# State-space mixer: GpSimd works on three units at a time, and TensorE adds the first and last parts of y in PSUM

## What was changed

GpSimd's product by C covers the three units of a group (A, A, B) in one instruction, with the last of the 8 groups split into two units and one. The first group's product is written straight into y's accumulator, which is now 128x3x512; the groups 1 to 6 are added, three units in one instruction. TensorE sums, in PSUM in the banks G that the experts used, the skip term (x_conv times a diagonal of D), the accumulator and the last group's products, with float32 matmuls by the identity: in slots 21, 22, 23 and in slot 0 of the next chunk, there ahead of turn1. VectorE takes y from PSUM. Of states two groups of three are kept. ScalarE's copies y_init, zs_copy and y1_copy go; the copy of xc goes to the banks F, behind the embedding of a later chunk. The remainder for the B and C rows is held in PSUM, and the weights' tiles cwg lie in the tensor work.

```diff
+        hs = [sb(f"hs{i}", [P, 3, CH]) for i in range(2)]
+        hc = sb("hc", [P, 3, CH])
+        d_diag = sb("d_diag", [P, 2, P])
...
-        ya = [sb(f"ya{i}", [P, 2 * CH]) for i in range(2)]
+        ya = sb("ya", [P, 3, CH])
...
+            def y_skip(c, par, post):
+
+                if post:
+                    pe.wait_ge(s_eg_ready, c * EX)
...
+                mm(y_a, d_diag[:, 0, :], xc[par][:, A], start=True, stop=False, skip_group_check=True)
+                mm(y_b, d_diag[:, 1, :], xc[par][:, B], start=True, stop=False, skip_group_check=True)
+
+            def y_sums(c):
+
+                pe.wait_ge(s_y_added, (c + 1) * N_ADD)
+                add_up([(y_a, ya[:, 0, :]), (y_a, ya[:, 1, :]), (y_b, ya[:, 2, 0:HALF]), (y_b, ya[:, 2, HALF:])],
+                       ident[:])
+
+            def y_last_pair(c):
+
+                pe.wait_ge(s_hc_ready, product_of(c, NG - 1) - 1)
+                add_up([(y_a, hc[:, 0, :]), (y_a, hc[:, 1, :])], ident[:], stop=True)
+
+            def y_last(c):
+
+                pe.wait_ge(s_hc_ready, product_of(c, NG - 1))
+                add_up([(y_b, hc[:, 2, 0:HALF]), (y_b, hc[:, 2, HALF:])], ident[:], stop=True).then_inc(s_y_done, 1)
...
+                    if post and u == 0:
+                        y_last(i - 1)
                     for slot in slots_of(u, post):
                         misc(slot, i, par, post, pre)
...
+                    if u == Y_AT["skip"]:
+                        y_skip(i, par, post)
+                    if u == Y_AT["sums"]:
+                        y_sums(i)
+                    if u == Y_AT["last_pair"]:
+                        y_last_pair(i)
...
-                wait(dve, s_hc_ready, c * NU + u - H_RING + 1)
+                group, j = divmod(u, 3)
+                if j == 0:
+                    wait(dve, s_hc_ready, product_two_back(c, group))
...
-                dve.wait_ge(s_y_added, (c + 1) * NU)
-                dve.wait_ge(s_zs_copied, c + 1)
-                v.tensor_tensor(yg[:, A], ya[par][:, A], zh[:, A], ALU.mult).then_inc(s_yg_ready, 1)
-                dve.wait_ge(s_y1_copied, c + 1)
-                v.tensor_tensor(yb[:], ya[par][:, CH:CH + HALF], G[1][:, HALF:2 * HALF], ALU.add).then_inc(s_yb_ready, 1)
-                dve.wait_ge(s_yb_ready, c + 1)
-                v.tensor_tensor(yg[:, B], yb[:], zh[:, B], ALU.mult).then_inc(s_yg_ready, 1)
+                dve.wait_ge(s_y_done, c + 1)
+                v.tensor_tensor(yg[:, A], zs[par][:, A], G[0], ALU.mult).then_inc(s_yg_ready, 1)
+                v.tensor_tensor(yg[:, B], zs[par][:, B], G[1][:, 0:HALF], ALU.mult).then_inc(s_yg_ready, 1)
...
+            def times_c(c, g, j0, j1):
+
+                pool.wait_ge(s_h_ready, c * NU + 3 * g + j1)
+                slot = g % G_RING
+                if j0 == 0:
+                    pool.wait_ge(s_c_group[slot], 48 * (c * (NG // G_RING) + g // G_RING + 1))
+                if g <= 1:
+                    wait(pool, s_y_done, c)
+                else:
+                    pool.wait_ge(s_y_added, c * N_ADD + g - 1)
+                dst = ya if g == 0 else hc
+                nc.gpsimd.tensor_tensor(dst[:, j0:j1, :], hs[g % 2][:, j0:j1, :], cg[slot][:, j0:j1, :], ALU.mult)\
+                    .then_inc(s_hc_ready, 1)
+
+            def add_y(c, g):
+
+                pool.wait_ge(s_hc_ready, product_of(c, g))
+                wait(pool, s_y_added, c * N_ADD + g - 1)
+                nc.gpsimd.tensor_tensor(ya[:], ya[:], hc[:], ALU.add).then_inc(s_y_added, 1)
+
+            def mixer_sums(c, u):
+
+                g, j = divmod(u, 3)
+                if j == 0 and 1 <= g - 1 <= N_ADD:
+                    add_y(c, g - 1)
+                if j == 2 and g < NG - 1:
+                    times_c(c, g, 0, 3)
+                if j == 1 and g == NG - 1:
+                    times_c(c, g, 0, 2)
+                if j == 2 and g == NG - 1:
+                    times_c(c, g, 2, 3)
```

More of the change, by code:

```diff
@@ L58 @@
 NU = len(UNITS)
-A_RING, H_RING, Y_RING, B_RING, G_RING = 3, 3, 2, 2, 2
+A_RING, B_RING, G_RING = 3, 2, 2
 NG = N // 2
+N_PROD = NG + 1
+N_ADD = NG - 2
 W_RING = 2
@@ L74 @@
              turn_cw=11, embed=(19, 20))
+Y_AT = dict(skip=21, sums=22, last_pair=23)
 ACT_AT = dict(copy1=0, x_evac=2, conv_tanh=3, scale_x=(0, 1), xc_high=4, z_evac=5, norm_apply2=5, copy2=7, gate_tanh=8, scores=9,
-              delta_evac=8, bc_high=7, bc_mid=8, y_init=11, cw_rows=11, lift_x=(11, 12), shift_x=(13, 14), y1_copy=0, xc_copy=21, zs_copy=23, relu=18, abs=19,
+              delta_evac=8, bc_high=7, bc_mid=8, cw_rows=11, lift_x=(11, 12), shift_x=(13, 14), xc_copy=21, relu=18, abs=19,
               exp=20, ln=20, norm_apply1=22)
@@ L165, in build @@
         bc = [sb(f"bc{i}", [96, CH], BF16) for i in range(2)]
-        split_r = sb("split_r", [64, CH])
         c_rows = sb("c_rows", [2 * N, CH])
@@ L172, in build @@
         c_home = nc.dram_tensor("c_home", (n_chunks, N, CH), F32, kind="Internal").ap()
-        decay, hs, hc = ([sb(f"{name}{i}", [P, CH])[:] for i in range(size)] for name, size in (
-            ("decay", A_RING), ("hs", H_RING), ("hc", Y_RING)))
-        work = sb("work", [P, 9, CH])
+        decay = [sb(f"decay{i}", [P, CH])[:] for i in range(A_RING)]
+        hs = [sb(f"hs{i}", [P, 3, CH]) for i in range(2)]
+        hc = sb("hc", [P, 3, CH])
+        d_diag = sb("d_diag", [P, 2, P])
+        work = sb("work", [P, 7 + 2 * W_RING, CH])
         et0, et1, eq, eg0, eg1, eh0, eh1 = (work[:, i, :] for i in range(7))
@@ L182, in build @@
                    for i in range(2)]
-        ya = [sb(f"ya{i}", [P, 2 * CH]) for i in range(2)]
-        yb = sb("yb", [P, HALF])
+        ya = sb("ya", [P, 3, CH])
         yg = sb("yg", [P, PK])
@@ L197, in build @@
         cw_home = nc.dram_tensor("cw_home", (n_chunks, E, CH), F32, kind="Internal").ap()
-        cwg = [sb(f"cwg{i}", [P, 2, CH]) for i in range(W_RING)]
+        cwg = [work[:, 7 + 2 * i:9 + 2 * i, :] for i in range(W_RING)]
         pb = [ctx.enter_context(nc.psum_tensor(f"pb{i}", [P, CH], F32)) for i in range(B_RING)]
@@ L298, in build @@
         s_xc_copied = sem("xc_copied")
-        s_zs_copied = sem("zs_copied")
-        s_y1_copied = sem("y1_copied")
         s_bc_hi = sem("bc_hi")
@@ L314, in build @@
         s_y_added = sem("y_added")
-        s_yb_ready = sem("yb_ready")
-        s_y_init = sem("y_init")
+        s_d_diag = sem("d_diag")
+        s_y_done = sem("y_done")
         s_yg_ready = sem("yg_ready")
@@ L385, in tok_tile, with product_of, product_two_back @@
             return F[first + tt // 2][:, (tt % 2) * D:(tt % 2) * D + D]
+        def product_of(c, g):
+            return c * N_PROD + (N_PROD if g == NG - 1 else g + 1)
+        def product_two_back(c, g):
+            return product_of(c, g - 2) if g >= 2 else product_of(c - 1, NG + g - 2)
         def slots_of(u, post):
@@ L428, in load_c @@
                     sp.sem_inc(s_c_home, 1)
-                wait(sp, s_hc_ready, c * NU + 3 * (g - G_RING + 1))
+                wait(sp, s_hc_ready, product_two_back(c, g))
                 slot = g % G_RING
@@ L450, in load_cw @@
                 slot = pair % W_RING
-                sp.dma_start(cwg[slot][:], cw_home[c][2 * pair:2 * pair + 2, :].unsqueeze(0).broadcast_to([P, 2, CH]))\
+                sp.dma_start(cwg[slot], cw_home[c][2 * pair:2 * pair + 2, :].unsqueeze(0).broadcast_to([P, 2, CH]))\
                     .then_inc(s_cw_pair[slot], 16)
@@ L573, in turn1 @@
             def turn1(c):
-                turn(c, 0, [])
+                turn(c, 0, [(s_ut_ready, c)])
             def in_x(c):
@@ L581, in in_z @@
             def in_z(c):
-                wait(pe, s_ut_ready, c)
+                wait(pe, s_yg_ready, 2 * (c - 1))
                 project(G[0], G[1][:, 0:HALF], D).then_inc(s_pz_done, 1)
@@ L609, in delta_bc @@
                         pe.wait_ge(s_h1_ready, c - 1)
-                    wait(pe, s_bc_r, c)
+                    wait(pe, s_bc_ready, c)
                     first_rows(*of_bc)
@@ L636, in spread, with add_up @@
                 last.then_inc(s_b_spread, 1)
+            def add_up(sums, weights, start=False, stop=False):
+                for j, (dst, src) in enumerate(sums):
+                    last = mm(dst, weights, src, start=start and j == 0, stop=stop and j == len(sums) - 1,
+                              skip_group_check=True)
+                return last
+            y_a, y_b = G[0], G[1][:, 0:HALF]
+            def y_skip(c, par, post):
+                if post:
+                    pe.wait_ge(s_eg_ready, c * EX)
+                else:
+                    pe.wait_ge(s_w2_ready, 1)
+                    pe.wait_ge(s_zs_ready, 2)
+                    pe.wait_ge(s_d_diag, 1)
+                mm(y_a, d_diag[:, 0, :], xc[par][:, A], start=True, stop=False, skip_group_check=True)
[10 more added lines that the diff above has]
```

(63 more changed lines are left out.)

## What the kernel has to compute

```python
def step(h, t_in):
    dt, b_t, c_t, x_t = t_in
    A_bar = jnp.exp(dt[:, :, None] * A[None, :, :])
    h = A_bar * h + dt[:, :, None] * b_t[:, None, :] * x_t[:, :, None]
    y_t = jnp.sum(h * c_t[:, None, :], axis=-1)
    return (h, y_t)
...
y = y + x_conv * D_param[None, None, :]
y = y * jax.nn.silu(z)
return jnp.einsum('bld,ed->ble', y, out_w) + out_b
```

## Baseline

| What | Value |
| --- | --- |
| time, median of 3 runs (lowest to highest) | 850.09 us (849.27 to 850.23) |
| profiled execution: its time, its span | 849.76 us, 848.0 us |
| busy in the span: PE, DVE, ACT, POOL | 554.1, 641.5, 491.2, 650.1 us |
| busy in one loop period (412 to 500 us): PE, DVE, ACT, POOL | 65.39, 74.83, 58.78, 79.21 of 88 us |
| the same near the end (675 to 763 us): PE, DVE, ACT, POOL | 64.05, 72.96, 40.08, 83.00 of 88 us |
| granted TensorE clock, 412 to 500 us | 0.84 |
| POOL's idle time before products by C, nearly all for a scan | 88.5 us |

### One profiled run, no edit

How to read it: one execution, slowest core, us unless ns; L and a number is a source line. 1 busy time by engine, 2 the same in 40 slices (tenths; PEclk the granted TensorE clock), 3 DMA queues, 4 the chain that set the end, 5 groups by cost and what they waited for, 6 DMA issues and landing times.

```text
span 848.0 us, 10724 instructions
## 1 busy us (share of the span) xinstructions
PE 554.1 (65%) x2794; PEld 301.1 (36%) x2794; DVE 641.5 (76%) x1023; ACT 491.2 (58%) x735; POOL 650.1 (77%) x547
## 2 busy tenths in 40 slices
PE   2425513167966698658956795679567965794597
PEld 2103101023543255324622362335333532352254
DVE  5535897578888878887888888888888888786143
ACT  3396658286567665776577647764685573432221
POOL 0106679878998989898998897989988999998112
PEclk9655655578997889688968896889778985797589
DMA  9223314212723254233432353234223422341021
GB/s 341 85 82 112 80 41 149 74 40 82 244 79 94 83 194 130 83 95 127 159 110 65 126 198 96 81 127 124 70 67 117 133 75 99 116 142 41 0 76 43
DMA packets 42907, 90.75 MB, mean 107 GB/s; under 512 B 5568, under 2 KB 28480, under 8 KB 41568
## 3 DMA queue, kind: packets, MB, share of 16 engines
q1 hardware_dynamic: 42848, 90.18, 32.0%
HBM read 85.57 MB, written 3.54 MB: 105 GB/s over the span
## 4 chain that ended last, share of the span: by engine, by line
issue 25%; POOL 20%; DVE 19%; PE 18%; ACT 12%; DMA 3%; SPq 1%; POOLq 1%; DVEq 1%; ACTq 0%
POOL hc L1563 9%; POOL work L1583 5%; PE pf L711 5%; POOL ya L1572 4%; ACT xs L803 3%; PE pf L531 3%; DVE stats L1119 2%; DVE pb L1195 2%; PE pf L568 2%; DVE hs L1203 2%; PE pg L531 2%; DVE pf L1136 1%; DVE pb L1198 1%; PE pf L595 1%; DVE h L1111 1%
## 5 line engine op out<-in xcount | busy, mean ns | idle before, releaser
L1563 POOL TENSOR_TENSOR hc<-hs,cg 128x512 f32<-128x512 f32 x192 | 254.4, 1325 | 88.5 <-DVE hs L1203 84.5
L1203 DVE TENSOR_TENSOR_SCAN hs<-decay,pb 128x512 f32<-128x512 f32 x192 | 234.3, 1221 | 46.6 <-ACT decay L950 15.6
L1572 POOL TENSOR_TENSOR ya<-ya,hc 128x512 f32<-128x512 f32 x192 | 243.4, 1267 | 15.5 <-POOL hc L1563 0.7
L630 PE MATMUL pb<-bc,sel 96*128 96x512 bf16 x128 | 61.6, 481 | 115.2 <-DVE hs L1203 109.9
L711 PE MATMUL pf<-w,work 128*128 128x192 f32 x576 | 118.5, 352 | 17.7 <-POOL work L1583 14.4
L711 PEld LDWEIGHTS pf<-w,work 128*128 128x128 f32 x576 | 100.2, 201 | 40.9 <-POOL work L1583 31.7
L1583 POOL TENSOR_TENSOR work<-work,cwg 128x512 f32<-128x512 f32 x64 | 81.2, 1268 | 34.7 <-DMA cwg<-cw_home 17.9
L950 ACT ACTIVATE decay<-dt,a_neg 128x504 f32<-128x504 f32 x128 | 89.9, 705 | 24.1 <-DVE hs L1203 10.9
L1195 DVE TENSOR_TENSOR pb<-pb,ut 128x512 f32<-128x512 f32 x128 | 87.8, 686 | 9.1 <-PE pb L630 6.4
L531 PE MATMUL pf<-x_parts,w_hi 128*128 128x512 f16 x240 | 70.7, 406 | 0.8 <-DVE work L1292 0.8
L977 ACT ACTIVATE work<-pf,half_unscale 128x512 f32<-128x512 f32 x40 | 27.3, 683 | 71.9 <-PE pf L531 71.9
(11 more groups left out here) (196 smaller groups left out, 1074.8 us busy)
## 6 DMA issues: line engine op xcount, KB each, us to landing
cg<-c_home SPq DMA_DIRECT2D x64, 512.0 KB, 3.7
cg<-c_home SPq DMA_DIRECT2D x128, 128.0 KB, 3.9
cwg<-cw_home SPq DMA_DIRECT2D x32, 512.0 KB, 4.2
xs<-in_x_dram SPq DMA_DIRECT2D x8, 1536.0 KB, 7.8
out_dram<-h SPq DMA_DIRECT2D x8, 384.0 KB, 2.7
work<-in_w_dram SPq DMA_DIRECT2D x2, 1152.0 KB, 12.4
w<-in_w_dram SPq DMA_DIRECT2D x1, 864.0 KB, 15.2
cg<-in_in_w_dram SPq DMA_DIRECT2D x1, 704.0 KB, 7.7
```

What stands on the lines that cost most here:

```text
L630: last = mm(dst[:], sel[:, n, :], bc[par][:, :], start=True, stop=True)
L1203: v.tensor_tensor_scan(hs[u % H_RING], decay[u % A_RING], b[:], 0.0, ALU.mult, ALU.add).then_inc(s_h_ready, 1)
L1563: g.tensor_tensor(hc[u % Y_RING], hs[u % H_RING], cg[slot][:, j, :], ALU.mult).then_inc(s_hc_ready, 1)
L1572: g.tensor_tensor(dst, dst, hc[u % Y_RING], ALU.add).then_inc(s_y_added, 1)
```

## Expected

GpSimd and VectorE were nearly full but not bounding every stretch; around turns a chain of waits without GpSimd's product did. Six turns at about +2.5 and the stage at +1 gave +20, about 10 came back: 858 us, range 832 to 878.

## Timing with the edit

The edit cost 2.7% of the run time.

With the change the kernel takes 873.07 us (872.23 to 873.97) against 849.68 us: a ratio of 1.0272, 95% interval 1.0255 to 1.0288, so 23 us slower. The span of the profiled execution is 871.3 us.

The account below looks back on a forecast made before the run.

Parts of the forecast that it names:

- The turns: Passage between chunks: transposes wait for the last product and its sum, +2.5 to 3.5 us each, six at about +2.5.
- the give-back: Last chunk, where GpSimd is busiest and nothing is transposed for a next one, and shorter end: about 10 us gained.
- the expert stage: Weighing stands behind a 3.4 us block and TensorE's expert matmuls wait: about 12 us against 11.5, +1 us per chunk.
- GpSimd's total: Some 13 us less per chunk, little on the path; if GpSimd paced the loop instead, about 822 us.
- a removed ScalarE copy: At the turn of a chunk, its removal gives back 0.4 us of the +2.5 to 3.5 us.
- the price of a small instruction: GpSimd: four elements take 202 ns, 512 take 1325, so three units in one about 3.4 us instead of 3.8 to 4.0.

## Afterwards

### Why the prediction was wrong in size and right in direction

**The main cause: GpSimd's work in groups of three units** (a unit is one 128x512 piece of the recurrence; a chunk of 512 tokens has 24, numbered from 0, and there are 8 chunks). With the products and sums cut back to single units, each at its own unit's place, and all else of the change kept, the kernel took 840.0 us (ratio to before 0.988, interval 0.986 to 0.990) instead of 873.1. The grouping costs 33 us; the rest of the change (a quarter of the sums moved to TensorE, fewer copies on ScalarE) gains about 10. The measured 23 us are the difference. GpSimd was busy 552 us with groups and 587 us with single units: the kernel with less GpSimd work is the slower one. A group's product cannot begin before the third scan, and product and sum then run for 6.9 us ahead of what others wait for. No run put three single instructions at the place of a group, so what the longer instruction costs and what its later place costs are not separated.

**Which step failed.** The forecast was 858 us, for 850 before: six turns (the passage from one chunk to the next) at about +2.5 us and seven expert stages at +1 as +20, and 10 given back by the last chunk and the end. These terms give +22 and not +20, and 850 + 20 - 10 is 860; that is not where it failed. The turns held. The two terms that failed are the give-back, where 2.4 us were lost instead of 10 gained, and the expert stage, which cost 2.08 us a chunk instead of 1. Together they were about 20 us too low. That the miss is 15 us and not more is luck in part: 9 us were gained in other units, which the sum did not have.

**Right: GpSimd's total is not what paces the loop.** The prediction took 13 us per chunk off GpSimd and said that little of it lies on the path. In sum 98 us came off (12 per chunk), and the kernel became slower. With single units 63 us came off, and a chunk in the loop took 88.7 us as before (88.6).

**Right, and nearly right in size: the turn.** It forecast 2.5 us for each of six turns, since TensorE now waits for the last product and sums it before it transposes the next chunk's input. The transposes began 5.4 us behind the last scan instead of 0.45, and the first three units of a chunk took 10.5 us instead of 7.45, 3.05 us on average at each of five turns; at the first turn, taken with chunk 0, 0.4 us were lost. With the transposes put ahead of that sum the three units took 8.3 us and the kernel 863.8. The 0.4 us that a removed ScalarE copy was to give back at the turn is that copy's own duration in the trace before (394 ns); no run shows it as a gain.

**Mis-sized: the expert stage** (units 13 to 20, where GpSimd also weighs one expert's hidden values per unit and TensorE's matmuls wait for it). The step was "about 12 us against 11.5, so +1 us per chunk". It measured +2.08 on average of seven chunks (from 1.1 to 3.5), 14.5 us. The mechanism was right: with groups kept and only the weighing moved ahead of product and sum, the stage went from 28.7 to 26.5 us, its length before, and the kernel to 861.7. What was wrong was to let the weighing stand behind one block of 3.4 us in a steady cycle of three units. At the first weighing of a chunk it stands behind a product and a sum, 6.9 us, that began only after the third scan: in one chunk its values waited 2.2 us for it (400.10 to 402.28), and TensorE idled at this place in every chunk, 1.2 to 2.7 us, where before it did so in the last chunk alone (1.3 us). The stage's length follows this: 27.7 us in the two chunks with 1.2 and 1.3 us of idle time, 29.0 in the three with 2.7, 28.3 in the one with 2.0. In one chunk of seven the granted clock fell as well (to 0.57, the next matmuls 2.65 us instead of 1.57), and there the stage took 30.0 us.

**Wrong: the give-back.** The prediction let the last chunk and the shorter end give back about 10. The last chunk, from its first to its last scan, took 75.5 us as before, and the stretch from the last scan on 74.3 against 71.9. All of TensorE's sums of the last chunk but the skip term (x_conv times D) stand behind its last grouped sum on GpSimd, and the output projection began 9.5 us behind the last scan instead of 5.6. With single units it began after 4.4 us and the stretch took 67.1, 4.8 us less than before, but the last chunk still took 75.9. So about half of the 10 us was there to be had, and most of that came another way than forecast: the sums kept TensorE's clock up, and the projection's 16 matmuls took 4.2 us instead of 7.6.

**Left out: the other stages.** The units outside the turn, the expert stage and the end became shorter by 9.2 us in all (5.4 in units 9 to 12, 3.8 in units 20 to 22), which the forecast did not price; which of the removed steps that is was not separated. With single units 8.1 us were gained ahead of the third chunk, which no term of the sum had either, and the loop was no faster than before.

**A reading that was off.** The row from which the price of a small instruction was taken (four elements, 202 ns) is a sum, not a product. The estimate from it, 3.4 us for three units in one, held: 3.53 and 3.47 us.

**A theory that fell on the way.** That a group hurts only where a wait stands close behind it was too narrow. With groups in the first nine units alone, far ahead of the weighings, the kernel took 859.7 us: the sum of the third group left GpSimd with a queue that it did not work off in the next three units, and the first weighing came 2.6 us late.

### What to carry to other kernels

On an engine that others wait for, work gathered into one instruction starts only when its last input is there, and delays everything behind it in order. Joining three instructions of 1.3 us into one of 3.5 saved a tenth of their time and put up to 6.9 us of work ahead of the next engine's input; count what stands behind, and how much slack the queue has before the next handover, before counting busy time. When a change has several parts, undo the one that saves the most busy time first: here that was the part which lost.

### What had not been expected of the hardware

At the turn TensorE's granted clock is higher with the summing matmuls than without them. Windows over the transposes, before and then after (length in us; busy us and count of PE, PEld, DVE, ACT, POOL; the granted clock as a share, the DMA engines' share, GB/s):

```profile
432.90:436.00 3.10, 2.90 (x19) 1.86 (x21) 3.00 (x6) 0.95 (x3) 3.02 (x3) 0.50 0.34 109
```

```profile
443.40:449.80 6.40, 4.53 (x29) 2.60 (x29) 5.24 (x8) 2.17 (x4) 3.46 (x3) 1.00 0.37 127
```

Before, TensorE had been nearly idle (idle for 4.33 and 3.19 us ahead of its last two steps) and transposed at 1.2 GHz, a granted clock of 0.50; after, the sums had just run, it was granted 1.00, and the same 16 transposes took 1.4 us (448.44 to 449.84) instead of 2.3 (433.37 to 435.67). It is so at all five turns of the loop: four transposes took 0.39 us after and 0.63 before. So about 0.9 of the 5 us by which the transposes were late was won back. The sums do not bring this every time: with single units and the transposes ahead of the last sum, four transposes took 0.63 us at four of the five turns, although the sum of the pair had just run. The Trainium skill, page "TensorE: Matmul & The Clock Gate", section "Part 1: The HAM clock gate", says that "the default state is throttled, and activity releases the throttle"; the rows of before and after agree.

The reverse, a clock that falls in idle time, is less regular. In one chunk of the expert stage 2.06 us of idle time were followed by a clock of 0.57; in three others 2.7 us were followed by matmuls at full speed (granted clock 1.00, 1.57 us). What decides it is not shown here.
